# A four-block graph network on one Trainium2 core: its 125-partition loads, each issued as 112 partitions and 13

## The chip, the cores and the metric

The kernel runs on one core of a Trainium2 chip. TensorE (PE in the profile) multiplies, VectorE (DVE), ScalarE (ACT) and GpSimd (POOL) do the rest, and SyncE (SP) issues nearly all transfers. Transfers run on 16 DMA engines that the core's queues share. The metric is the device time in microseconds (us); lower is better.

## The reference, cut to what matters

The input is a graph of 3125 nodes with 128 features and 50000 edges. Four graph layers stand one behind the other, each with a layer norm and a relu ahead of it and a residual sum behind it:

```python
h = relu(layernorm(x)); x = x + attention(h, src, dst)                 # softmax over a node's edges, elu
h = relu(layernorm(x)); x = x + convolutions(h, edge_index)            # 3 normalised convolutions
h = relu(layernorm(x)); x = x + recurrent(h, edge_index)               # below
h = relu(layernorm(x)); x = x + bi_interaction(h, edge_index, edge_weight)

def recurrent(x, ...):                                                 # 5 layers of a gated recurrent unit
    h = pad(x, 256 columns)
    for l in range(5):
        agg = segment_sum((h @ W[l])[src], dst)
        gi, gh = agg @ w_ih.T + b_ih, h @ w_hh.T + b_hh
        r, z = sigmoid(gi_r + gh_r), sigmoid(gi_z + gh_z)
        h = (1 - z) * tanh(gi_n + r * gh_n) + z * h
    return relu(relu(concat(h, x) @ l0_w.T + l0_b) @ l1_w.T + l1_b)
```

## The kernel before

The 3125 nodes are 25 tiles (T) of 125 rows, so `P = 125` partitions are used wherever a partition is a node; 128 are used where a partition is a feature. The graph is held as a dense 3125 x 3125 table of edge counts, A, in SBUF. Columns are worked in seven chunks of 4, 4, 4, 4, 3, 3 and 3 tiles (up to 500 columns).

Attention goes over 49 steps, one for each pair of a chunk of rows and a chunk of columns. In each step DVE forms the logits (L1235) and weighs them with A (L1243), ACT takes the exponential (L1087), PE turns the tiles (L1189) and multiplies them with the normed features (L1169). Those features come in by `fetch` (L981), one transfer per step into a ring of three buffers; SP issues the load for step s+2 during step s. Behind each chunk of rows SP stores the new x (L992) and its normed form (L997) and loads the next residual (L987). Late in the stage three loads (L1027) bring the normed rows back for the first convolution: `early`, from the table xh1D. They are scaled into fp16 pairs (L1138 on ACT, L1310 on DVE) and multiplied with A by L1202.

The convolutions load the first residual back as one transfer of 1562.5 KB (L1361) and use it in their third layer.

The recurrent block has 5 layers of 7 chunks. L1768 multiplies the node states G (fp16 pairs, high and low part) with A: 50 matmuls for a chunk and a half of the features, 100 from the second layer on. L1793 computes the gates of the chunk before, ACT and DVE bend and mix them, L1754 turns the new state, and ACT (L1945) and DVE (L2033) split it into a pair. G itself is still being read by the rest of the layer, so the pairs of the first five chunks go to a table in HBM, hnD (L1684), and come back at the layer's end, once the last product has read G: first 16 tiles, HELD, in one transfer of 2000 KB (L1701, semaphore Ga_in), then 3 tiles in one of 375 KB (L1713, Gb_in). The pairs of the last two chunks are written straight into G. While the first transfer runs PE has the gates of chunk 5; then it waits for Ga_in, multiplies the 16 tiles for both halves (64 matmuls), computes the gates of chunk 6, and waits for Gb_in. SP works its list in program order: the 2000 KB load, the pair of chunk 4, the 375 KB load (which waits until that pair has landed), the states of chunk 5 (L1678), the old state of chunk 6 (L1673). There are four such layer changes.

GpSimd meanwhile adds the edge weights into a table WT in HBM by 391 indirect transfers of 128 entries each (L894), every one waiting until the one before it has landed. The last block multiplies by rows of that table: 25 tiles, each loaded in one transfer of 1562.5 KB over 128 partitions (L1736), with L1888; its residual comes back by L1722 (1562.5 KB over 125 partitions) and is added by L2077.

Of the kernel before, what the change touches and what calls it, by code (L numbers as in the profile page):

```python
# [7 lines left out]
P = 125  # L8
# [38 lines left out]
RP, RX = 3, 3  # L47
# [112 lines left out]
def twice_of(wcol):  # L160

    return wcol[:, 1, :].bitcast(f16).rearrange("p (r d) -> p r d", d=2)


# [738 lines left out]
def attention(nc, sem, PS, x, aW, xhD, x1D, xh1D, A, trow, ident, identh, col, scat_sems, scatD, WT, room, work, landed, split):  # L903
    with ExitStack() as c:
# [67 lines left out]
        with nc.Block() as block:  # L972
            @block.sync
            def _(sp):
                sp.dma_start(W[:], aW).then_inc(loaded, 16)

                def fetch(s):
                    g = steps[s][1]
                    if s >= RX:
                        sp.wait_ge(mm_r, cells_of(s - RX)[-1] + 1)  # L980
                    sp.dma_start(xh[:, s % RX, 0:len(segs[g]), :], xhD[:, segs[g][0]:segs[g][-1] + 1, :]).then_inc(xh_in[s % RX], 16)  # L981

# [24 lines left out]
                for s, (ch, g) in enumerate(steps):  # L1007
                    if s + 1 < len(steps):
                        if s == 0:
                            fetch(0)  # L1010
                            fetch(1)
                        if s + 2 < len(steps):
                            fetch(s + 2)
                    if s == 0:
                        residual(0)
                    if s % 2 and 18 + s // 2 < ZF:
                        clear(18 + s // 2)
                    if ch and g == 5:
                        stores(ch - 1)
                    if ch and g == 6:  # L1020
                        normed(ch - 1)
                        residual(ch)
                    for s_, lo, hi in GROUPS:
                        if s == over[s_]:
                            sp.wait_ge(l_r, units_to(s))
                            sp.wait_ge(xh_out, 16 * (CHUNK[hi - 1] + 1))
                            sp.dma_start(early[:, lo:hi, :], xh1D[:, lo:hi, :]).then_inc(landed[s_], 16)  # L1027
                stores(SC - 1)
# [38 lines left out]
            def _(act):  # L1067
# [71 lines left out]
                turned(SC - 1)  # L1139
                act.wait_ge(landed[0], 16)  # L1140
                highs(0, NQ)
                smooth(SC - 1)
                highs(NQ, 2 * NQ)
                act.wait_ge(landed[1], 16)
                highs(2 * NQ, 4 * NQ)
                act.wait_ge(landed[2], 16)
                highs(4 * NQ, FIRST[SC - 1])
# [5 lines left out]
            def _(pe):  # L1153
# [8 lines left out]
                def product(e):  # L1162
                    ch, j = cell_list[e]
                    s = ch * SC + CHUNK[j]
                    pe.wait_ge(xh_in[s % RX], 16 * (s // RX) + 16)
                    if ch >= 2 and j == 0:
                        pe.wait_ge(hT_r, ch - 1)
                    pe.wait_ge(ev_r, e + 1)
                    nc.tensor.matmul(PS[ch % 2][:, 0:width(e)], xh[:, s % RX, j - FIRST[CHUNK[j]], :], PT[:, e % RP, 0:width(e)],  # L1169
                                     start=(j == 0), stop=(j == T - 1)).then_inc(mm_r, 1)  # L1170
# [39 lines left out]
            def _(dve):  # L1210
# [90 lines left out]
                for lo in range(0, T, NQ):  # L1301
                    hi = min(T, lo + NQ)
                    dve.wait_ge(hi_r, hi)
                    for s_, first_, _ in GROUPS:
                        if first_ == lo:
                            dve.wait_ge(landed[s_], 16)
                    if hi > FIRST[SC - 1] >= lo:
# [6 lines left out]
def convolutions(nc, sem, PS, cW, cB, scat_sems, scatD, WT, x1D, x2D, hTD, xhTD, A, ident, identh, col, feat, work, landed, split):  # L1314


    with ExitStack() as c:
# [33 lines left out]
        with nc.Block() as block:  # L1351
# [6 lines left out]
            def _(sp):  # L1358
                sp.wait_ge(agg_r, B0)
                sp.wait_ge(landed[4], 16 * SC)  # L1360
                sp.dma_start(x2, x1D).then_inc(x1_in, 16)  # L1361

# [128 lines left out]
            def _(dve):  # L1491
# [39 lines left out]
                def total(s):  # L1531
# [4 lines left out]
                    if s >= B0:  # L1536
                        u = x2[:, tiles_of(s), :]
                        dve.wait_ge(x1_in, 16)
                        dn(V_.tensor_tensor(u, u, v, ALU.add))
                        spread(u, s, 1)  # L1540
# [31 lines left out]
def recurrent(nc, sem, PS, bih, bhh, l0b, l1b, b1, b2, out, scat_sems, scatD, WT, VD, whhD, l0D, l1D, w12D, x2D, xhTD, hnD, hTD,  # L1572
# [5 lines left out]
    with ExitStack() as c:  # L1578
# [5 lines left out]
        G = feat  # L1584
# [69 lines left out]
        with nc.Block() as block:  # L1654
# [5 lines left out]
            def _(sp):  # L1660
# [30 lines left out]
                for l in range(GL):  # L1691
# [3 lines left out]
                    for ch in range(2, SC):  # L1695
                        state(l, ch - 1)
                        if ch == SC - 1:
                            sp.wait_ge(agg_r, l * SC + SC)
                            if l < GL - 1:
                                sp.wait_ge(st_out, 16 * stored(l, KEPT - 1, 1))  # L1700
                                sp.dma_start(G[:, 0:HELD], hnD[:, 0:HELD]).then_inc(Ga_in, 16)  # L1701
                            else:
# [8 lines left out]
                        if ch == SC - 1 and l < GL - 1:  # L1711
                            sp.wait_ge(st_out, 16 * stored(l, KEPT, 0))
                            sp.dma_start(G[:, HELD:first[KEPT]], hnD[:, HELD:first[KEPT]]).then_inc(Gb_in, 16)  # L1713
                        states_out(l, ch - 1)
# [6 lines left out]
                dense(2)  # L1721
                sp.dma_start(x3[:], x2D).then_inc(x3_in, 16)  # L1722
                sp.dma_start(W[:].rearrange("p a b -> p (a b)"), w12D).then_inc(x3_in, 16)
# [21 lines left out]
            def _(pe):  # L1745
# [58 lines left out]
                for l in range(GL):  # L1804
# [8 lines left out]
                    e = 2 * (l * SC + KEPT)  # L1813
                    pe.wait_ge(Ga_in, 16 * (l + 1))
                    for half in range(2):
                        add(l + 1, 0, half, 0, HELD)
                    turn(l, SC - 2, 1)
                    gates(l, SC - 1)
                    pe.wait_ge(Gb_in, 16 * (l + 1))
                    pe.wait_ge(lo_r, e + 2)  # L1820
# [93 lines left out]
                for j in range(JOINT, T):  # L1914
                    pe.wait_ge(w_in[j % RING], 16 * (j // RING) + 16)
                pe.wait_ge(x3_in, 64)
                for ch in range(SC):
# [99 lines left out]
            def _(dve):  # L2017
# [51 lines left out]
                dn = Done(dve, chain)  # L2069
                dve.wait_ge(x3_in, 64)  # L2070
                dn(V_.tensor_tensor(bsum[:], bb[:, 0], bb[:, 1], ALU.add))
# [81 lines left out]
```

## Time and profile before

| | |
|---|---|
| median of 3 runs | 2316.76 us (2313.5 to 2317.67) |
| profiled execution, its own time | 2314.51 us |
| its span, first to last instruction | 2312.7 us |
| PE busy | 2150.6 us, 93% |
| DVE, ACT, POOL busy | 996.9, 772.9, 669.5 us |
| HBM read and written | 100.38 and 83.17 MB, 79 GB/s over the span |

The span is cut into 40 slices of 57.8 us. A digit is the busy share in tenths, PEclk the granted TensorE clock in tenths of full speed, DMA the mean busy share of the 16 DMA engines:

```profile
PE   5899798998899995989999999999999999999998
DVE  8699799999644463331212111211121211113303
PEclk9999756999999997999999999999999999999999
DMA  6200272445211123332222322223222322125783
```

The attention is slices 5 to 10, the convolutions 11 to 15, the recurrent block 15 to 36, the last block the rest. PE is nearly always busy in the recurrent block, which has more than half of the time, and the DMA engines are mostly idle there. A queue row names the engine that issues with a q (SPq), and a transfer's own duration is not in its issue row: the row tells when it was issued, and the row of what waited for it when it had landed.

### The profile page before, as it was taken

To read this page: it belongs to the slowest core of one execution; us is meant where nothing else is said; L and a number is where in the kernel's file an instruction comes from. 1 tells how busy PE (TensorE), PEld (TensorE's weight loads), DVE (VectorE), ACT (ScalarE), POOL (GpSimd) and SP (SyncE) were. 2 spreads that over 40 slices of the span, in tenths; PEclk is the share of its full clock that TensorE was granted. 3 is DMA by queue.
4 is the path that set the end of the run, shared out by engine and by line. 5 is a ranking of instruction groups with operands and counts; after the bars stand their busy time and mean duration, and the time that the engine had idled before them with its cause. 6 is when DMAs were issued, how large, how long until landed. Compare 5 with 4: busy or idle time off the path is not lost.

```text
span 2312.7 us, 27747 instructions
## 1 busy us (share of the span) xinstructions
PE 2150.6 (93%) x9972; PEld 1202.8 (52%) x9973; DVE 996.9 (43%) x2800; ACT 772.9 (33%) x1417; POOL 669.5 (29%) x495
## 2 busy tenths in 40 slices
PE   5899798998899995989999999999999999999998
PEld 3455486555455543444455544564445544455545
DVE  8699799999644463331212111211121211113303
ACT  3688687988723332220111111111111111112200
POOL 3000001011144443434444344433444344441000
PEclk9999756999999997999999999999999999999999
DMA  6200272445211123332222322223222322125783
GB/s 181 79 9 9 81 243 67 161 145 187 107 9 1 29 36 86 58 82 47 32 45 38 71 39 37 36 60 66 27 32 47 76 34 32 18 38 145 274 305 133
DMA packets 185931, 185.25 MB, mean 80 GB/s; under 512 B 110527, under 2 KB 172819, under 8 KB 181854
## 3 DMA queue, kind: packets, MB, share of 16 engines
q1 hardware_dynamic: 123372, 176.69, 23.3%
q0 software_dynamic: 56752, 1.28, 7.2%
q10 hardware_dynamic: 5681, 5.62, 0.7%
q8 instruction: 76, 1.25, 0.2%
q14 instruction: 50, 0.41, 0.1%
HBM read 100.38 MB, written 83.17 MB: 79 GB/s over the span
## 4 chain that ended last, share of the span: by engine, by line
PE 57%; DMA 3%; DVE 1%; ACT 0%; issue 0%; DVEq 0%
PE banks L1768 26%; PE banks L1793 22%; PE banks L1888 6%; DMA room<-hnD 3%; PE banks L1846 1%; PE banks L1754 1%; PE banks L1907 0%; PE banks L1855 0%; DVE HN L2056 0%; DVE banks L2051 0%; ACT banks L1966 0%; DVE HN L2053 0%; PE banks L1863 0%; PE banks L1871 0%; DVE big L2114 0%
## 5 line engine op out<-in xcount | busy, mean ns | idle before, releaser
L894 POOL DMA_INDIRECT WT<-lists x321 | 497.1, 1548 | 719.9 <-DMA WT<-lists 712.4
L1768 PE MATMUL banks<-big,room 125*128 125x500 f16 (+1 forms) x3150 | 606.2, 353 | 20.1 <-DMA room<-hnD 15.9
L1768 PEld LDWEIGHTS banks<-big,room 125*128 125x128 f16 x3150 | 306.4, 97 | 310.1 <-DMA room<-hnD 16.7
L1793 PE MATMUL banks<-aT,V 128*128 128x500 f32 (+1 forms) x756 | 296.4, 538 | 3.0 <-DVE HN L2056 3.0
L1793 PE MATMUL banks<-H,U 128*128 128x500 f32 (+1 forms) x732 | 292.4, 540 | 0.6 <-issue 0.5
L1793 PEld LDWEIGHTS banks<-aT,V 128*128 128x128 f32 x756 | 143.1, 190 | 145.0 <-issue 97.2
L2044 DVE SCALAR_TENSOR_TENSOR HN<-banks,bh,HN 128x500 f32<-128x500 f32 (+1 forms) x70 | 47.7, 682 | 367.6 <-ACT HN L1964 344.7
L1793 PEld LDWEIGHTS banks<-H,U 128*128 128x128 f32 x732 | 137.0, 190 | 125.9 <-issue 90.1
L1964 ACT ACTIVATE HN<-banks,bs 128x500 f32<-128x500 f32 (+1 forms) x70 | 44.3, 633 | 372.3 <-PE banks L1793 372.3
L1169 PE MATMUL banks<-room,work 125*128 125x500 f32 (+1 forms) x350 | 154.7, 553 | 8.6 <-ACT room L1094 6.7
L894 POOL DMA_INDIRECT WT<-work x70 | 109.7, 1567 | 141.4 <-DMA WT<-work 137.8
L2033 DVE SCALAR_TENSOR_TENSOR stg<-banks,stg 125x512 f16<-125x512 f32 (+1 forms) x40 | 26.4, 659 | 279.1 <-ACT stg L1945 279.1
L859 PE MATMUL banks<-ohp,ohs 128*125 128x500 f16 x471 | 132.5, 391 | 13.2 <-DVE ohp L773 8.2
L773 DVE TENSOR_SCALAR ohp<-pairs,wcol 128x500 f16<-128x500 f16 x471 | 135.3, 344 | 0.0
L1888 PE MATMUL banks<-big 125*128 125x500 f32 (+1 forms) x350 | 134.6, 543 | 0.0
L1412 PE MATMUL banks<-big,work 125*128 125x500 f16 (+1 forms) x650 | 128.7, 356 | 0.3 <-PEq L972 0.3
L1087 ACT ACTIVATE work<-work,mx 125x500 f32<-125x500 f32 (+1 forms) x175 | 117.4, 671 | 26.5 <-DVE work L1235 24.5
L1966 ACT ACTIVATE banks<-banks,bs 128x500 f32<-128x500 f32 (+1 forms) x70 | 42.5, 607 | 241.0 <-PE banks L1793 241.0
L1235 DVE SCALAR_TENSOR_TENSOR work<-room,mx 125x500 f32<-125x500 f32 (+1 forms) x175 | 118.4, 677 | 5.5 <-PE banks L1189 4.8
L2051 DVE TENSOR_TENSOR banks<-banks,H 128x500 f32<-128x500 f32 (+1 forms) x68 | 43.0, 633 | 179.7 <-ACT banks L1966 179.7
L1945 ACT ACTIVATE stg<-banks 125x512 f16<-125x512 f32 (+1 forms) x40 | 22.8, 570 | 283.1 <-PE banks L1754 283.1
L1243 DVE SCALAR_TENSOR_TENSOR work<-work,big 125x500 f32<-125x500 f32 (+1 forms) x175 | 108.0, 617 | 7.2 <-ACT work L1087 6.4
(308 smaller groups left out, 2424.2 us busy)
## 6 DMA issues: line engine op xcount, KB each, us to landing
big<-WT SPq DMA_DIRECT2D x25, 1562.5 KB, 8.1
WT<-zero SPq DMA_DIRECT2D x39, 980.0 KB, 9.0
hTD<-HN SPq DMA_DIRECT2D x40, 250.0 KB, 2.2
hnD<-stg SPq DMA_DIRECT2D x32, 250.0 KB
room<-hnD SPq DMA_DIRECT2D x4, 2000.0 KB
H<-hTD SPq DMA_DIRECT2D x16, 500.0 KB, 4.9
work<-xhD SPq DMA_DIRECT2D x28, 250.0 KB
hTD<-HN SPq DMA_DIRECT2D x30, 187.5 KB, 2.3
```

The source lines that it names most:

```text
L773: last = V_.tensor_scalar(ohp[:, w % 2, k], pairs[:], slot(w)[:, k:k + 1], None, ALU.is_equal)
L859: last = nc.tensor.matmul(PS[w % 2][0:P, 0:WC], ohs[:, w % 2, k, 0:P], ohp[:, w % 2, k], start=(k == 0), stop=(k == SPAN - 1))
L894: nc.gpsimd.indirect_dma_start(out=WT, out_offset=bass.IndirectOffsetOnAxis(ap=lists[:, 0, t - first:t - first + 1], axis=0), in_=lists[:, ...
L1087: nc.scalar.activation(slot(s, q)[:, 0:w], slot(s, q)[:, 0:w], ACT.Exp, bias=mx[:, 2, FIRST[ch] + q:FIRST[ch] + q + 1]).then_inc(e_r, 1)
L1169: nc.tensor.matmul(PS[ch % 2][:, 0:width(e)], xh[:, s % RX, j - FIRST[CHUNK[j]], :], PT[:, e % RP, 0:width(e)], start=(j == 0), stop=(j == ...
L1235: V_.scalar_tensor_tensor(slot(s, q)[:, 0:w], trow[:, cols(g)], lift[:, FIRST[ch] + q:FIRST[ch] + q + 1], half[:, s % 2, 0:w], ALU.add, AL ...
L1243: V_.scalar_tensor_tensor(slot(s, q)[:, 0:w], slot(s, q)[:, 0:w], 2.0, A[:, a, cols(g)], ALU.min, ALU.mult, accum_out=part[:, a, g:g + 1]) ...
L1412: nc.tensor.matmul(PS[s % 2][:, 0:w], g[:, j, part, :], A[:, j, ch * CH:ch * CH + w], start=(j == 0 and part == 0), stop=False)
L1768: last = nc.tensor.matmul(SUMS[s % 2][half][:, 0:wid(ch)], rows_, A[:, j, cols(ch)], start=(j == 0 and part == 0), stop=(j == T - 1 and pa ...
L1793: last = nc.tensor.matmul(PS[bank][:, 0:w], wt_[:, kt, g:g + 128], v[:, kt, 0:w], start=(n == 0), stop=(n == len(terms) - 1))
L1888: return nc.tensor.matmul(PS[ch][:, 0:w], xc[:, j, :], wt[0:P, j % RING, ch * CH:ch * CH + w], start=(j == 0), stop=(j == T - 1))
L2044: V_.scalar_tensor_tensor(n, PS[3][:, 0:w], bh[:, 4 + hf:5 + hf], n, ALU.add, ALU.mult).then_inc(state_r, 1)
```

## The change

A helper issues a load as two transfers on the same queue, partitions 0 to 111 and 112 to 124, each adding 16 to the semaphore, and every wait on such a semaphore counts 32 where it counted 16:

```diff
+def in_two(eng, to, of, arrived):
+
+    for a in (slice(0, 112), slice(112, P)):
+        eng.dma_start(to[a], of[a]).then_inc(arrived, 16)
...
-                    sp.dma_start(xh[:, s % RX, 0:len(segs[g]), :], xhD[:, segs[g][0]:segs[g][-1] + 1, :]).then_inc(xh_in[s % RX], 16)
+                    in_two(sp, xh[:, s % RX, 0:len(segs[g]), :], xhD[:, segs[g][0]:segs[g][-1] + 1, :], xh_in[s % RX])
...
-                            sp.dma_start(early[:, lo:hi, :], xh1D[:, lo:hi, :]).then_inc(landed[s_], 16)
+                            in_two(sp, early[:, lo:hi, :], xh1D[:, lo:hi, :], landed[s_])
...
-                sp.dma_start(x2, x1D).then_inc(x1_in, 16)
+                in_two(sp, x2, x1D, x1_in)
...
-                                sp.dma_start(G[:, 0:HELD], hnD[:, 0:HELD]).then_inc(Ga_in, 16)
+                                in_two(sp, G[:, 0:HELD], hnD[:, 0:HELD], Ga_in)
...
-                            sp.dma_start(G[:, HELD:first[KEPT]], hnD[:, HELD:first[KEPT]]).then_inc(Gb_in, 16)
+                            in_two(sp, G[:, HELD:first[KEPT]], hnD[:, HELD:first[KEPT]], Gb_in)
...
-                sp.dma_start(x3[:], x2D).then_inc(x3_in, 16)
+                in_two(sp, x3[:], x2D, x3_in)
...
-                    pe.wait_ge(Ga_in, 16 * (l + 1))
+                    pe.wait_ge(Ga_in, 32 * (l + 1))
```

That makes 124 transfers of 62: 49 of the attention's features, 3 of `early`, 1 of the convolutions' residual, 4 and 4 of G, 1 of the last residual. The stores (L992, L997, L1684) and the loads of x in the attention (L987) stay as one transfer over 125 partitions.

SP's queue at one layer change, before; `room` is the buffer of G, `stg` that of the pairs, and H and HN are the old and new state:

```order
L1673 DMA H<-hTD 128x2x375 [waits g_hn_out,g_state_r,g_gate_r]
L1701 DMA room<-hnD 125x8192 [waits g_st_out,g_agg_r]
L1684 DMA hnD<-stg 125x6x128 [waits g_lo_r]
L1713 DMA room<-hnD 125x1536 [waits g_st_out]
L1678 DMA hTD<-HN 128x375 [waits g_state_r] x2
```

The same place now (L168 is the helper's line):

```order
L1679 DMA H<-hTD 128x2x375 [waits g_hn_out,g_state_r,g_gate_r]
L168 DMA room<-hnD 112x8192 [waits g_st_out,g_agg_r]
L168 DMA room<-hnD 13x8192
L1690 DMA hnD<-stg 125x6x128 [waits g_lo_r]
L168 DMA room<-hnD 112x1536 [waits g_st_out]
L168 DMA room<-hnD 13x1536
L1684 DMA hTD<-HN 128x375 [waits g_state_r] x2
```

Nothing has changed its place; each load has its second part right behind it, without a wait of its own. The second place is the end of the attention on SP's queue, before, where `room` is the buffer of `early`:

```order
L1027 DMA room<-xh1D 125x1024 [waits a0_xh_out,a0_l_r]
L992 DMA x1D<-work 125x384 [waits a0_x1_r]
L997 DMA xh1D<-work 125x384 [waits a0_xh_r]
L987 DMA work<-in_x_dram 125x3x128 [waits early_x1_out,a0_xh_r]
L1027 DMA room<-xh1D 125x768 [waits a0_xh_out,a0_l_r]
```

And now:

```order
L168 DMA room<-xh1D 112x1024 [waits a0_xh_out,a0_l_r]
L168 DMA room<-xh1D 13x1024
L998 DMA x1D<-work 125x384 [waits a0_x1_r]
L1003 DMA xh1D<-work 125x384 [waits a0_xh_r]
L993 DMA work<-in_x_dram 125x3x128 [waits early_x1_out,a0_xh_r]
L168 DMA room<-xh1D 112x768 [waits a0_xh_out,a0_l_r]
L168 DMA room<-xh1D 13x768
```

Here too only the loads of `early` are doubled; the two stores and the load of x between them keep their place and their shape.

## Rows read from the trace of the kernel before

**Rows 1.** The page: chain that ended last, shares of the span by line.
```profile
PE banks L1768 26%; PE banks L1793 22%; PE banks L1888 6%; DMA room<-hnD 3%; PE banks L1846 1%; PE banks L1754 1%; PE banks L1907 0%; PE banks L1855 0%; DVE HN L2056 0%; DVE banks L2051 0%; ACT banks L1966 0%; DVE HN L2053 0%; PE banks L1863 0%; PE banks L1871 0%; DVE big L2114 0%
```

**Rows 2.** Waits: engine, line waited for: us in total, times, longest.
```profile
PE banks L1768 <- DMA room<-hnD: 15.9, 4, 8.9
...
PEld banks L1169 <- DMA work<-xhD: 2.2, 4, 0.9
DVE work L1235 <- PE banks L1189: 4.8, 11, 0.7
```

**Rows 3.** First layer change in order: start us, us, engine, line, [idle before <-releaser].
```profile
1021.59 0.28 SPq L1701 DMA_DIRECT2D room<-hnD  x1
...
1023.04 0.27 SPq L1684 DMA_DIRECT2D hnD<-stg  x1
...
1039.46 15.95 PE L1768 MATMUL banks<-big,room 125*128 125x500 f16 x64 [8.90 <-DMA room<-hnD]
...
1041.66 0.26 SPq L1713 DMA_DIRECT2D room<-hnD  x1
1041.97 0.82 SPq L1678 DMA_DIRECT2D hTD<-HN  x2
...
1048.66 0.32 SPq L1673 DMA_DIRECT2D H<-hTD  x1
```

**Rows 4.** The other three layer changes, same columns: matmuls behind the transfer.
```profile
1301.39 13.71 PE L1768 MATMUL banks<-big,room 125*128 125x500 f16 x64 [2.48 <-DMA room<-hnD]
...
1567.85 2.50 PE L1768 MATMUL banks<-big,room 125*128 125x500 f16 x11 [2.46 <-DMA room<-hnD]
...
1833.93 2.29 PE L1768 MATMUL banks<-big,room 125*128 125x500 f16 x10 [2.09 <-DMA room<-hnD]
```

**Rows 5.** Stretches: engines busy, then granted clock, DMA share, GB/s.
```profile
1030.00:1034.00 4.00, 0.56 (x4) 0.30 (x2) 2.02 (x4) 1.82 (x4) 1.55 (x1) 0.97 0.31 131
1039.00:1044.00 5.00, 4.54 (x11) 1.62 (x12) 0.00 (x0) 0.00 (x0) 2.48 (x2) 0.50 0.50 106
2140.00:2152.00 12.00, 12.00 (x49) 7.54 (x48) 7.62 (x41) 6.91 (x16) 0.00 (x0) 1.00 1.00 418
```

**Rows 6.** End of attention, columns as rows 3.
```profile
605.72 0.29 SPq L1027 DMA_DIRECT2D room<-xh1D  x1
606.05 0.34 SPq L992 DMA_DIRECT2D x1D<-work  x1
...
610.55 0.25 SPq L997 DMA_DIRECT2D xh1D<-work  x1
...
614.68 0.92 PE L1177 MATMUL banks<-room 128*125 128x128 f32 x6 [0.56 <-ACT room L1100]
...
615.39 0.28 SPq L987 DMA_DIRECT2D work<-in_x_dram  x1
...
616.99 0.56 DVE L1258 TENSOR_TENSOR work<-banks,den 125x384 f32<-125x384 f32 x1 [6.76 <-DMA xh1D<-work]
...
619.51 0.36 DVE L1266 TENSOR_SCALAR room<-room 125x384 f32<-125x384 f32 x1 [1.97 <-DMA work<-in_x_dram]
...
623.20 12.90 PE L1202 MATMUL banks<-big,work 125*128 125x500 f16 x50 [7.60 <-DVE work L1310]
```

**Rows 7.** Attention as one stretch, columns as rows 5.
```profile
369.00:616.00 247.00, 223.58 (x1029) 140.39 (x1028) 227.16 (x618) 218.05 (x436) 32.88 (x54) 0.97 0.44 153
```

**Rows 8.** Last scatter, the residual and the first weights, columns as rows 3.
```profile
2114.27 1.55 POOL L894 DMA_INDIRECT WT<-lists  x1 [5.54 <-DMA WT<-lists]
...
2128.07 0.69 DVE L2077 TENSOR_TENSOR big<-big,banks 125x512 f32<-125x512 f32 x1 [12.32 <-PE banks L1863]
...
2135.92 1.38 SPq L1736 DMA_DIRECT2D big<-WT  x3
```

**Rows 9.** The line of the scatters, all 391.
```profile
DMA to landing us min/median/max: 2.8/3.0/11.7
```

**Rows 10.** Start of the last product, columns as rows 3.
```profile
2160.47 6.98 PE L1888 MATMUL banks<-big 125*128 125x500 f32 x14
```

More of the change, by code:

```diff
@@ L1139, in _ @@
                 turned(SC - 1)
-                act.wait_ge(landed[0], 16)
+                act.wait_ge(landed[0], 32)
                 highs(0, NQ)
@@ L1143, in _ @@
                 highs(NQ, 2 * NQ)
-                act.wait_ge(landed[1], 16)
+                act.wait_ge(landed[1], 32)
                 highs(2 * NQ, 4 * NQ)
-                act.wait_ge(landed[2], 16)
+                act.wait_ge(landed[2], 32)
                 highs(4 * NQ, FIRST[SC - 1])
@@ L1164, in product @@
                     s = ch * SC + CHUNK[j]
-                    pe.wait_ge(xh_in[s % RX], 16 * (s // RX) + 16)
+                    pe.wait_ge(xh_in[s % RX], 32 * (s // RX) + 32)
                     if ch >= 2 and j == 0:
@@ L1305, in _ @@
                         if first_ == lo:
-                            dve.wait_ge(landed[s_], 16)
+                            dve.wait_ge(landed[s_], 32)
                     if hi > FIRST[SC - 1] >= lo:
@@ L1537, in total @@
                         u = x2[:, tiles_of(s), :]
-                        dve.wait_ge(x1_in, 16)
+                        dve.wait_ge(x1_in, 32)
                         dn(V_.tensor_tensor(u, u, v, ALU.add))
@@ L1818, in _ @@
                     gates(l, SC - 1)
-                    pe.wait_ge(Gb_in, 16 * (l + 1))
+                    pe.wait_ge(Gb_in, 32 * (l + 1))
                     pe.wait_ge(lo_r, e + 2)
@@ L1915, in _ @@
                     pe.wait_ge(w_in[j % RING], 16 * (j // RING) + 16)
-                pe.wait_ge(x3_in, 64)
+                pe.wait_ge(x3_in, 80)
                 for ch in range(SC):
@@ L2069, in _ @@
                 dn = Done(dve, chain)
-                dve.wait_ge(x3_in, 64)
+                dve.wait_ge(x3_in, 80)
                 dn(V_.tensor_tensor(bsum[:], bb[:, 0], bb[:, 1], ALU.add))
```

## The prediction

> **What bounds the kernel now.** I read the chain that ended last first, since it says which work sets the end. It is PE's: the products with A and the gates, and among them one transfer, the load of G at a layer change, with 3% of the span [rows 1]. The waits say what that transfer really costs: PE stood before L1768 four times for it, 15.9 us in total, 8.9 at most [rows 2]. The chain shows some 18 us for each of the four, because it follows a transfer back to its issue; most of that lies beside the gates of chunk 5. Only the 15.9 us can be had back. I then read the layer changes in order of time. In the first the load is issued at 1021.59 and PE goes on at 1039.46, 17.9 us later, after 8.90 us of idleness [rows 3]. In the other three the gates have twice the terms and take longer, so the idleness is only 2.48, 2.46 and 2.09 us [rows 4].
>
> The stretches say why the load is slow. While it alone has the queue, the DMA engines are busy for 0.31 of their time and move 131 GB/s; while weights come in over 128 partitions, the share is 1.00 and the rate 418 GB/s [rows 5]. 131 / 418 is 0.313, and 5 of 16 engines are 0.3125: the load over 125 partitions runs on five engines at the full speed of each. Five is the largest number up to 16 that divides 125, and 16 the largest that divides 128. If the number of engines follows from that, 112 partitions get 16 engines and 13 get 13.
>
> The page "DMA: Bandwidth & Descriptors" of the Trainium skill says just this under "Why a DMA increments its semaphore by 16 and not by 1": a transfer uses the largest number of engines, up to 16, that divides the slowest dimension of both sides. The share of 0.31 agrees; that 112 gives 16, no run here has shown yet.
>
> **The load of G.** 2000 KB are 2.048 MB; at 131 GB/s they take 15.6 us, and 17.9 less 15.6 leaves 2.2 us of fixed time with rounding. Now each of 13 engines has 8 of the 125 rows and three have 7, against 25 rows on each of five. At 418 GB/s that is 5.0 us (8/7.8 of 4.9). With the 2.2 us and 0.3 for the second issue, as long as the first's 0.28 [rows 3], the load lands 7.5 us after its issue. In the first layer change that is 1029.1; PE comes to it at 1039.46 - 8.90 = 1030.56, so 1.5 us are to spare. In the other three the wait is the last 2.1 to 2.5 us [rows 4] of about the same 17.9, so PE comes some 15.5 us after the issue and 8 us are to spare. All four waits go: **15.9 us**. For the unknown rate the ends are 131 GB/s, where nothing is won, and 418; I take 418, as both are loads from HBM in rows of more than 12 KB. At 250 GB/s it would land after 10.7 us, still too early to matter in three layer changes, and 1.7 us too late in the first.
>
> **The clock behind the first wait.** The 64 matmuls behind the first wait take 15.95 us, the same 64 in the second change 13.71 [rows 3, 4]. From 1039 to 1044 the granted clock is 0.50, its level of 1.2 GHz [rows 5], after PE had stood for 8.90 us. Behind the waits of 2.48 us no such loss shows. Without the long wait the 64 should take 13.71: **2.2 us** (0 to 2.2).
>
> **What is late next at a layer change.** The pair of chunk 4 (L1684) is still one store on five engines and queues behind the load; then it lands some 2 us after it, near 1031, and the 375 KB load, issued at 1041.66 before [rows 3], goes out there, about 10 us earlier. PE needs it only after the 64 products and the gates of chunk 6, past 1050. The new states (L1678) follow at 1032.6, when DVE has them, in place of 1041.97. They took 6.7 us until the old state of chunk 6 could be issued (1048.66) and L1793 could go on at about 1055.4, right behind the products: at most the same 6.7 gives an issue at 1039.3. The load is 187.5 KB over 128 partitions, 0.192 MB / 418 = 0.5 us and 2.2 fixed, so it lands at 1042.0, while PE comes at 1030.56 + 13.71 = 1044.3. Two microseconds are to spare; the other end is the 6.8 us it may have taken before (no wait stood there), 1046.1 and 1.8 too late. I cost this at nothing; if it fails, 1 to 2 us of the first change are lost.
>
> **The end of the attention.** Here DVE stands 6.76 us for the store of xh1D (L997), and 1.97 for the load of x (L987) [rows 6]. Both are behind the 500 KB load of `early` of 605.72 on the same five engines: 0.512 MB at 131 GB/s are 3.9 us, and 1.2 at 418. So what queues behind it lands 2.7 us earlier. The store alone needs 0.192 MB / 131 = 1.5 us and 2.2 fixed; issued at 610.55 it lands by 614.3 if nothing is ahead. Then L1258 waits for PE instead, whose L1177 ends at 614.68 + 0.92 = 615.60: 1.3 us earlier than 616.99. The load of x waits for the store of x1 (606.05), which then lands near 611 or 612, so it is issued near 612 and not at 615.39, and needs 4.1 us (619.51 - 615.39): 616. The next DVE instruction L1266 then follows the exponential, 0.6 + 0.6 us behind L1258, at 616.8 and not 619.51: **2.7 us**, which L1310 and PE's L1202 (idle 7.60 us for it) pass on. The ends are 0 and 3.3 us (1.3 + 1.97).
>
> **The attention's steps.** 49 loads become pairs. PE waits for them four times, 2.2 us in total [rows 2], and DVE is busy for 227 of 247 us [rows 7]: DVE sets the pace, and of its waits on PE (4.8 us in eleven) only a part can stem from a late load. I take 0, with 4.8 as the upper end.
>
> **What the change adds.** 62 further issues of 0.28 us on SP are 17 us, but SP's rows are 0.3 us long with gaps of many us between them [rows 3, 6]; what stands behind a pair is 0.3 us later, and where that counts it is in the sums above. The residual of the convolutions and that of the last block have no waiter on the path: L2077 waits 12.32 us for PE, not for its load [rows 8]. The scatters of GpSimd are a chain of their own and get nothing taken away but delay. The last one starts at 2114.27, and the slowest of all needed 11.7 us to land [rows 8, 9], so 2126 at worst. The first weights are issued at 2135.92 and used at 2160.47 [rows 8, 10], 24.6 us later, where the 1.6 MB need 3.8 us and the fixed 2.2. With everything 21 us earlier they could go out as late as 2133 without being missed: the scatters do not become the bound.
>
> **Sum.** 15.9 + 2.2 + 2.7 = 20.8 us. The profiled execution took 2314.51 us itself (span 2312.7 and 1.8 around it), so 2293.7. The median of the runs is 2.2 us above the profiled one, which by the same difference gives 2296.0. I take 2295.
>
> **Rivals.**
> *The pair is no faster than the one.* If 131 GB/s were what this pattern of rows gets from HBM and not the five engines, the pair would take 15.6 us in all and 0.3 more: four times 0.3 on 2316.76, so 2318. For it: nothing in the trace shows a load over 112. Against it: a share of 0.31 of engine time; engines held up by HBM would show busy and slow. 6%. The same page, under "Rules for kernel authors", advises against two transfers to disjoint partition halves, since both spread over the same 16 engines and serialize. It would give this rival's time; row 5 shows the premise of all 16 engines not met by 125 partitions.
> *A part only.* The load lands 1.7 us late in the first change or the old state of chunk 6 does, and the end of the attention gives nothing, being held by PE's L1177 and the exponential: 20.8 less 2.7 less 1.7 to 4, so 14 to 16 us, 2299 to 2303. For it: margins of 1 to 1.5 us in the first change. 15%.
> *The attention's steps gain too.* Of the 4.8 us of DVE's waits 2 to 4.8 go: 2289 to 2293. Against it: the feature loads are seldom waited for. 14%.
> *Slower: a feature pair is late at each step.* SP issues both parts only when a buffer of the ring is free. Should the pair land 0.6 us later than the single load (0.3 for the issue, 0.3 for 13 further rows behind a clearing of WT) and all 49 steps wait for it, 29 us come against 18: 2326. It decides once the four late loads of today become more than 30. For it: four are late already; against: five-engine transfers are the slow ones. 4%.
>
> **Chances.** The forecast has 61%, with 2292.5 to 2299 as its own range. About 0.2%, 4.6 us, is what a measurement of this kernel can tell from no change. The forecast, the part and the larger gain are all faster, 0.90; the first rival is no change, 0.06; the last slower, 0.04. The range 2289 to 2303 leaves out the first and the last rival and a little on either side.
>
> **What the profile of the changed kernel would show.** No wait of PE for room<-hnD, or one under 2 us in the first layer change alone; DMA at full share for some 5 us behind each issue; granted clock 1.00 behind the first; 64 products in 13.7 us; the 375 KB load issued 10 us earlier after the large one; DVE's wait for xh1D in the attention's end at 5.4 us or less and gone for x. The prediction is wrong if the share stays at 0.31 behind the issue, if PE stands as long for Gb, H or V in place of G, or if waits for work<-xhD grow.

## The result, and the profile after

| | before | after |
|---|---|---|
| median | 2317.20 us (2313.50 to 2317.67, 4 runs) | 2296.63 us (2294.20 to 2300.83, 4 runs) |
| ratio | | 0.9917, 95% interval 0.9898 to 0.9936 |
| profiled execution, its span | 2314.51, 2312.7 us | 2300.83, 2299.0 us |

The kernel is faster by 0.8%. The predicted 2295 is near the median, but its largest term, the load of G, was sized wrong, as the trace shows. The profiled execution of after is the slowest of its four, 4.2 us above their median, and that of before is 2.7 below its own. So the traces differ by 13.7 us of span where the medians differ by 20.6.

The page's chain, which [rows 1] answers to, has the transfer at 0% for 3%:

```profile
PE banks L1774 26%; PE banks L1799 24%; PE banks L1894 6%; PE banks L1852 1%; PE banks L1760 1%; DMA room<-hnD 0%; PE banks L1913 0%; PE banks L1861 0%; DVE HN L2062 0%; DVE banks L2057 0%; ACT banks L1972 0%; DVE HN L2059 0%; PE banks L1869 0%; PE banks L1877 0%; DVE big L2120 0%
```

The waits of the kernel after (us in total, times, longest; columns as [rows 2]) have one for the load of G:

```profile
DVE work L1241 <- PE banks L1195: 4.8, 11, 0.7
...
PE banks L1774 <- DMA room<-hnD: 2.3, 1, 2.3
```

Before it was 15.9 us in four waits. The line of the weight loads (PEld) for work<-xhD, 2.2 us before, is gone, and DVE's 4.8 us in eleven waits on PE are what they were [rows 2]. The first layer change, as in [rows 3] (start, us, engine, line, [idle before]):

```profile
1020.83 0.78 SPq L168 DMA_DIRECT2D room<-hnD  x2
1022.28 0.27 SPq L1690 DMA_DIRECT2D hnD<-stg  x1
1032.13 15.39 PE L1774 MATMUL banks<-big,room 125*128 125x500 f16 x64 [2.33 <-DMA room<-hnD]
1033.81 0.74 SPq L168 DMA_DIRECT2D room<-hnD  x2
1034.60 0.83 SPq L1684 DMA_DIRECT2D hTD<-HN  x2
1038.59 0.32 SPq L1679 DMA_DIRECT2D H<-hTD  x1
...
1290.87 13.70 PE L1774 MATMUL banks<-big,room 125*128 125x500 f16 x64
```

From issue to use are 11.3 us (17.9 before). The last row is the second change: no idleness, and none in the third and fourth. The stretches of the first load (columns as [rows 5]) say where the predicted 5.0 us at 418 GB/s went:

```profile
1021.00:1023.00 2.00, 2.00 (x9) 1.25 (x8) 0.56 (x1) 0.49 (x1) 0.95 (x1) 1.00 0.65 131
1023.00:1025.00 2.00, 2.00 (x8) 1.19 (x7) 1.15 (x2) 0.62 (x2) 0.00 (x0) 1.00 1.04 279
1025.00:1027.00 2.00, 1.80 (x6) 0.76 (x4) 1.30 (x4) 1.18 (x3) 0.00 (x0) 1.00 1.04 303
1027.00:1029.00 2.00, 1.69 (x6) 1.06 (x7) 1.41 (x3) 0.42 (x1) 0.00 (x0) 1.00 1.01 246
...
1033.00:1035.00 2.00, 2.00 (x7) 0.72 (x6) 0.00 (x0) 0.00 (x0) 1.09 (x1) 0.62 0.28 15
```

The share went from 0.31 to about 1.0: all 16 engines work. (A packet counts in the stretch in which it starts, so a short stretch can show a little more than 1.) But they move 246 to 303 GB/s, which is 15 to 19 for an engine; the five engines of before had 131 / 5 = 26 each. The last row is the clock behind the wait: 0.62 of full speed, where I expected 1.00.

The end of the attention, against [rows 6]:

```profile
606.55 0.75 SPq L168 DMA_DIRECT2D room<-xh1D  x2
607.35 0.29 SPq L998 DMA_DIRECT2D x1D<-work  x1
610.90 0.25 SPq L1003 DMA_DIRECT2D xh1D<-work  x1
612.89 0.28 SPq L993 DMA_DIRECT2D work<-in_x_dram  x1
...
615.02 0.92 PE L1183 MATMUL banks<-room 128*125 128x128 f32 x6 [0.56 <-ACT room L1106]
616.04 0.56 DVE L1264 TENSOR_TENSOR work<-banks,den 125x384 f32<-125x384 f32 x1 [5.47 <-PE banks L1183]
617.18 0.36 DVE L1272 TENSOR_SCALAR room<-room 125x384 f32<-125x384 f32 x1 [0.59 <-ACT room L1110]
620.87 12.20 PE L1208 MATMUL banks<-big,work 125*128 125x500 f16 x50 [4.93 <-DVE work L1316]
```

Neither wait of DVE names a transfer any more: L1264 waits for PE and L1272 for the exponential. The first row is the load of `early` that the rest queues behind; the load of x goes out at 612.89 and not at 615.39.

### The profile page after: what moved, and what is told of

Its sections match the earlier page's. It is cut to its first block, busy times and chain, and to the rows that moved or that the text cites. A ratio compares the mean times of both kernels' runs of the same rounds, so it can differ in the third digit from the quotient of the medians.

```text
span 2299.0 us, 27809 instructions
## 1 busy us (share of the span) xinstructions
PE 2152.8 (94%) x9972; PEld 1204.6 (52%) x9973; DVE 996.6 (43%) x2800; ACT 772.3 (34%) x1417; POOL 668.7 (29%) x495
## 3 DMA queue, kind: packets, MB, share of 16 engines
q0 software_dynamic: 56752, 1.28, 7.2%
q8 instruction: 76, 1.25, 0.2%
## 4 chain that ended last, share of the span: by engine, by line
PE 59%; DVE 1%; DMA 0%; ACT 0%; issue 0%; SPq 0%; DVEq 0%
PE banks L1774 26%; PE banks L1799 24%; PE banks L1894 6%; PE banks L1852 1%; PE banks L1760 1%; DMA room<-hnD 0%; PE banks L1913 0%; PE banks L1861 0%; DVE HN L2062 0%; DVE banks L2057 0%; ACT banks L1972 0%; DVE HN L2059 0%; PE banks L1869 0%; PE banks L1877 0%; DVE big L2120 0%
## 5 line engine op out<-in xcount | busy, mean ns | idle before, releaser
L1799 PE MATMUL banks<-aT,V 128*128 128x500 f32 (+1 forms) x756 | 296.9, 539 | 3.0 <-DVE HN L2062 3.0
L1799 PE MATMUL banks<-H,U 128*128 128x500 f32 (+1 forms) x732 | 292.4, 540 | 0.5 <-issue 0.5
L1799 PEld LDWEIGHTS banks<-aT,V 128*128 128x128 f32 x756 | 143.5, 191 | 145.5 <-issue 98.2
L1799 PEld LDWEIGHTS banks<-H,U 128*128 128x128 f32 x732 | 137.0, 190 | 125.8 <-issue 90.2
L865 PE MATMUL banks<-ohp,ohs 128*125 128x500 f16 x471 | 133.6, 394 | 12.6 <-DVE ohp L779 7.5
L1418 PE MATMUL banks<-big,work 125*128 125x500 f16 (+1 forms) x650 | 130.3, 359 | 0.3 <-PEq L978 0.3
L1195 PEld LDWEIGHTS banks<-ident,work 125*125 125x125 f32 x625 | 82.2, 192 | 57.4 <-DVE work L1249 28.7
```

What stands on the lines that cost most here:

```text
L865: last = nc.tensor.matmul(PS[w % 2][0:P, 0:WC], ohs[:, w % 2, k, 0:P], ohp[:, w % 2, k], start=(k == 0), stop=(k == SPAN - 1))
L1195: last = nc.tensor.transpose(bank(e)[0:P, q * P:(q + 1) * P], slot(s, q)[:, n * P:(n + 1) * P], ident[0:P, 0:P])
L1418: nc.tensor.matmul(PS[s % 2][:, 0:w], g[:, j, part, :], A[:, j, ch * CH:ch * CH + w], start=(j == 0 and part == 0), stop=False)
L1799: last = nc.tensor.matmul(PS[bank][:, 0:w], wt_[:, kt, g:g + 128], v[:, kt, 0:w], start=(n == 0), stop=(n == len(terms) - 1))
```

## The experiments

Two things were open: which part of the change brings what, and why 16 engines moved G at two thirds of the speed that five had each. In all of them "landed" is the time from the issue of the large load to PE's first use, where PE waits for it.

### Only the loads of G

```diff
 # before.py with in_two, and:
-sp.dma_start(G[:, 0:HELD], hnD[:, 0:HELD]).then_inc(Ga_in, 16)
+in_two(sp, G[:, 0:HELD], hnD[:, 0:HELD], Ga_in)      # Gb alike, waits 32
```

> Only the two loads of G at a layer change are pairs; the other 54 loads stay single. Theory A (the gain is where it was predicted): PE's waits for room<-hnD shrink from 15.9 us to about 2.3 as in the changed kernel, the end of the attention stays as before (L1258 waits 6.8 us for the store of xh1D), and the time is 14 to 16 us below the kernel before, so near 2302. Rival B (the gain of 20 us has other sources than the layer changes, such as the attention's 49 loads): less than 10 us.

Measured: 2300.73 us (2296.02 to 2304.45, 6 runs) against 2314.56, ratio 0.9935 (0.9923 to 0.9947): 15 us, between 12 and 18 (the medians themselves differ by 13.8). That is theory A; rival B, less than 10 us, falls. The layer change looks as in after, and the waits of the attention's end remain:

```profile
1035.75 15.39 PE L1774 MATMUL banks<-big,room 125*128 125x500 f16 x64 [2.45 <-DMA room<-hnD]
```
```profile
DVE work L1264 <- DMA xh1D<-work: 7.5, 1, 7.5
```

### All but the loads of G

The reverse: after.py with L1707, L1719 and their waits as before.

> The reverse: G's loads single as before, the other 54 loads pairs. Theory A: PE's waits for room<-hnD are 15 to 16 us as before, and only the end of the attention gives 2.7 to 3 us; the time is 2 to 4 us below before. Rival B: 6 us or more. Rival C (the 49 pairs of the attention cost something): 0 or above before.

Measured: 2311.74 us (2308.60 to 2316.09, 11 runs) against the same 2314.56, ratio 0.9989 (0.9980 to 0.9998): 2.5 us, between 0.5 and 4.6, again as in theory A. PE's four waits for G are back (15.5 us in total), the transfers' waits in the attention are gone. So 15 us are G's and 2.5 the rest's; together 17.5, within the interval of the whole change (0.9917 of 2317.2: 19.2 us, 14.8 to 23.6).

### G cut elsewhere: 100 + 25 and 124 + 1

```diff
-in_two(sp, G[:, 0:HELD], hnD[:, 0:HELD], Ga_in)
+in_two(sp, G[:, 0:HELD], hnD[:, 0:HELD], Ga_in, 100)      # or 124
```

> The changed kernel with G's loads cut at 100 partitions: 100 and 25 in place of 112 and 13. Theory A (the number of engines is the largest divisor up to 16: 10 for 100, 5 for 25): five engines carry 10 + 5 = 15 rows, 15/25 of 15.6 us and 2.6 fixed: about 12 us from the issue to PE's start in the first layer change, so a wait of about 3 us there and none in the others. Rival B (any pair is as good as another, it is the second transfer that helps): the same 11.3 us as with 112 and 13.

> The changed kernel with G's loads cut at 124 partitions: 124 and 1. Theory A: 124 goes over 4 engines with 31 rows each (124 = 4 x 31), so the load takes 31/25 of 15.6 us and more, 22 to 23 us from the issue; PE waits about 13.5 us in the first change and about 7 in each other, 34 in all, and the kernel is slower than the one before by 10 to 20 us. Rival B (a pair as such helps): waits as with 112 and 13, 2.3 us in all.

Measured: 2304.88 us for 100 + 25, landed after 15.8 us, a wait of 6.8. For 124 + 1 it was 2365.53 us, slower than before: four waits, 64.8 us in total. Stretches during the load and the row of PE, of 100 and then of 124:

```profile
1026.00:1029.00 3.00, 2.49 (x9) 1.30 (x8) 2.10 (x5) 1.64 (x3) 0.00 (x0) 1.00 0.64 175
...
1038.12 15.04 PE L1774 MATMUL banks<-big,room 125*128 125x500 f16 x64 [6.84 <-DMA room<-hnD]
```
```profile
1025.00:1030.00 5.00, 2.00 (x9) 1.18 (x7) 2.81 (x6) 1.82 (x4) 0.00 (x0) 1.00 0.25 66
...
1049.12 16.10 PE L1774 MATMUL banks<-big,room 125*128 125x500 f16 x64 [22.12 <-DMA room<-hnD]
```

The shares are 0.64 and 0.25, so 10 and 4 of 16 engines: the number of engines is the largest divisor up to 16 of the part that is moving, as for 125 (0.31) and 112 (1.0). That bears out the part of theory A that counts the engines, and rival B falls: the second part alone does not help. But each engine has 17.5 and 16.5 GB/s, not 26, so both loads were later than expected: 15.8 us for some 12, and 31.1 for 22 to 23. That four engines have 16.5 each, 66 in all, excludes HBM's total rate, or that of 16 engines, as what holds them back.

### The table and the buffer of 128 rows

The pairs, their table in HBM and G's destination get three further rows, which DVE sets to zero once in the buffer of the pairs, and both loads of G are one transfer again. The stores of the pairs go over 128 partitions too:

```diff
-    hnD = dram("hnD", (P, T, 2, S2), f16)
+    hnD = dram("hnD", (LANE, T, 2, S2), f16)
...
-        stg = sb("stg2", [P, NQ, 2, 128], f16)
+        wide = sb("stg2", [128, NQ, 2, 128], f16)
+        stg = wide[0:P]
...
-                    sp.dma_start(hnD[...], stg[:, 0:rows[ch]]).then_inc(st_out, 16)
+                    sp.dma_start(hnD[...], wide[:, 0:rows[ch]]).then_inc(st_out, 16)
...
-                                in_two(sp, G[:, 0:HELD], hnD[:, 0:HELD], Ga_in)
+                                sp.dma_start(wide_G[:, 0:HELD], hnD[:, 0:HELD]).then_inc(Ga_in, 16)
```

> The changed kernel, but G's table in HBM and the buffer of the pairs have 128 rows (the last three zero), and both the stores of pairs and the two loads of G are single transfers over 128 partitions. In the changed kernel the pair of 112 and 13 moved only 246 to 303 GB/s at full share. Theory A (what slows it is the cut that 112 rows over 16 engines make, 7 rows each, or the second transfer behind the first): 128 rows go at the 418 GB/s of the weights, 5.0 us and 2.2 fixed, 7.3 us from the issue, PE does not wait in the first change and the time is 2 to 4 us below the changed kernel. Rival B (16 engines on this table, whose rows are 25.6 KB apart, get no more than some 280 GB/s from HBM): 10 to 11 us as with the pair.

Measured: 2291.33 us (2289.16 to 2293.75, 4 runs) against 2316.57, ratio 0.9890 (0.9874 to 0.9907): 25.5 us, between 21.5 and 29. Its median is 5.3 us below that of after, where 2 to 4 were expected. The two were not timed side by side, and the intervals of their ratios overlap by 0.0009; their runs do not overlap (2289.16 to 2293.75, and 2294.20 to 2300.83). What of the 5.3 us is the faster load and what the faster stores, no run separates. SP, PE and the stretches:

```profile
1019.58 0.32 SPq L1709 DMA_DIRECT2D room<-hnD  x1
1021.03 0.37 SPq L1692 DMA_DIRECT2D hnD<-stg  x1
1027.86 0.32 SPq L1721 DMA_DIRECT2D room<-hnD  x1
1028.38 13.70 PE L1776 MATMUL banks<-big,room 125*128 125x500 f16 x64
...
1023.00:1025.00 2.00, 2.00 (x8) 1.20 (x7) 1.36 (x4) 1.07 (x2) 0.00 (x0) 1.00 1.05 426
```

426 GB/s at the same full share, 27 for an engine. The 375 KB load goes out 8.3 us after the large one, and it waits for the pair of chunk 4 between them, which queues behind the large one. PE takes G 8.8 us after the issue without a wait, and the 64 products take 13.70: this is the layer change that I had predicted for the pair. Theory B, that this table gives 16 engines no more than some 280 GB/s, falls.

### What slows an engine: the second transfer, or the store?

Three kernels: G over 125 partitions in one transfer with 3 further rows behind it (into partitions that nothing reads); 112, then 13 only once 112 has landed; and the pair, with the store of chunk 4 held back until it has landed:

```diff
+sp.dma_start(wide_G[P:128, 0:HELD], hnD[0:3, 0:HELD]).then_inc(Ga_in, 16)   # behind the single load
```
```diff
+sp.wait_ge(Ga_in, 32 * l + 16)                # between 112 and 13
```
```diff
+                            sp.wait_ge(Ga_in, 32 * (l + 1))
                         pairs_out(l, ch - 2, 1)
```

> The changed kernel, but the large load of G is again a single transfer over 125 partitions, with a second small one of 3 further rows (into partitions not used) right behind it. Theory C (a second transfer right behind slows the first): per engine the rate falls from 26 to 17 GB/s as with the cut at 124, and the load takes 25 us or more. Theory D (it is how the rows of the large transfer fall on the engines): 131 GB/s and 18 to 19 us as before.

> The changed kernel, but SP waits for the 112 partitions of the large load before it issues the 13. Theory C: the 112 alone run at about 418 GB/s, 1.835 MB in 4.4 us, so with 2.2 fixed the 13 are issued 7 us behind the 112. Theory D or B: 280 GB/s or less, 6.6 us and 2.2, so 9 us or more; then 13 rows follow in about 3 us, and PE's wait in the first change grows from 2.3 to 4 to 6 us.

> The changed kernel, but the store of the last pair (256-byte pieces, five engines), which ran beside the large load of G, is issued only when that has landed. Theory E (the store slows the load): the load at full share reaches about 400 GB/s and lands 7.5 to 8.5 us from the issue, with no wait of PE in the first change. Theories B and D: 10.5 to 11.3 us as before, PE waits about 2 us. The 375 KB load goes out about 3 us later than in the changed kernel, which nothing waits for.

Measured, one run each: 2321.26, 2300.27 and 2295.43 us. One stretch in the middle of the load, of each in this order:

```profile
1024.00:1028.00 4.00, 2.40 (x9) 1.46 (x9) 2.29 (x5) 1.84 (x5) 0.00 (x0) 1.00 0.32 131
```
```profile
1025.00:1027.00 2.00, 1.54 (x5) 0.57 (x3) 1.55 (x3) 1.18 (x3) 0.00 (x0) 1.00 1.01 287
```
```profile
1025.00:1027.00 2.00, 1.49 (x6) 0.98 (x6) 1.55 (x3) 0.57 (x1) 0.00 (x0) 1.00 1.18 287
```

A second transfer behind the single one leaves its engines at 26 GB/s. (It landed after 19.7 us, 1.9 more than before; 0.3 are its issue and 0.6 a further row at 26 GB/s, and 1.0 I can't place.) The 112 alone have 287 GB/s; the 13 were issued 9.0 us behind them, and PE waited 4.0 us, both as expected if the second transfer does no harm. The pair without the store has 287 GB/s too, and landed after 11.0 us against 11.3. Neither neighbour is the cause; the slow rate belongs to the 112 rows themselves.

### Whose rows meet: 120 + 5, 64 + 64, 112 + 16

What is left is how the rows of one transfer fall to the engines. The Trainium skill, in "SBUF — State Buffer" under "Door 1: The DMA port swizzle", gives a map: transfers enter SBUF by 16 ports, partitions come to ports in groups of four, and p and p + 32 of the same half have the same port. In "DMA: Bandwidth & Descriptors", "The descriptor swizzle", it says that 128 partitions are dealt out so that each engine writes one port. From the map I worked out how long the rows take if the engines get blocks of consecutive rows (7 each of 112, 8 each of 120), all start together, and engines that meet at a port share the 26 GB/s that one of them had before. The blocks, other than for the uncut 128, and the sharing are my assumptions. These estimates stand in the table below. Five of the eight loads had been timed by then, and the 26 GB/s come from the uncut 125 itself, so only three further cuts test the map: 120 + 5 from after, and 64 + 64 and 112 + 16 in the kernel with 128 rows, where each transfers the same bytes as the uncut one.

```diff
-sp.dma_start(wide_G[:, 0:HELD], hnD[:, 0:HELD]).then_inc(Ga_in, 16)
+in_two(sp, wide_G[:, 0:HELD], hnD[:, 0:HELD], Ga_in, 64, 128)      # or 112, 128
```

> As the changed kernel, but the two loads of G cut 120 + 5. Computes the same. By the largest divisor 120 partitions get 15 engines with 8 rows each. Three theories of why the cut rows moved at about 17 GB/s for each engine. P, shared ports: engines slow each other when the rows that they write at the same time enter SBUF by the same of its 16 ports. The page 'SBUF - State Buffer' of the Trainium skill, under 'Door 1: The DMA port swizzle', says that partitions come to ports in groups of four and that partition p and p+32 of the same half have one port. Rows written in step at 26 GB/s for a port would by that map take 7.5 us for 112 + 13 (measured: some 8.5), 13.2 for 100 + 25 (measured 13.6) and 15.7 for 125 (measured 15.6); for 120 + 5 engine i and engine i + 4 always meet, 12.6 us, so with the 2.5 us fixed the load lands 15.1 us after its issue, PE waits some 6 us in the first change, and the GB/s in the first microseconds are near 165 to 200 with 15 of 16 engines busy. R, rows for each engine: 8 rows each ran at 26 GB/s, so 391 GB/s, 5.2 us, 7.7 after the issue, no wait. S, a part of a tile: every load that is a slice runs at 17 GB/s for each engine, 255 GB/s, 8.0 us, 10.5 after the issue, a wait of 1.5 us.

> As the kernel with the pairs' table of 128 rows, but both loads of G cut 64 + 64. Computes the same; 2.1 MB as there. Uncut they landed 8.3 us after the issue or sooner, at up to 426 GB/s, with 8 rows for each engine. Cut, each half has 16 engines with 4 rows each, and engine i and i + 8 write partitions 32 apart. P (shared ports): 209 GB/s, 10.0 us, with 2.5 fixed 12.5 after the issue, near 1032; PE waits 3 to 4 us in the first change and in no other. S (a part of a tile): 272 GB/s, 7.7 us, 10.2 after the issue, a wait of 1.5. R or any theory by which 128 full rows are fast however cut: 7.5 after the issue, no wait. The Trainium skill's page 'DMA: Bandwidth & Descriptors' gives under 'The descriptor swizzle' the uncut 128 partitions to the engines so that each writes one port, and under 'Rules for kernel authors' calls two halves not worth it, as they serialize over the same 16 engines; it would make this equal to the uncut one.

> As the kernel with the pairs' table of 128 rows, but both loads of G cut 112 + 16. Computes the same. P and S: 7 rows each on 16 engines, then 1 each, 270 to 300 GB/s, 7.5 to 8 us and 2.5 fixed, 10 to 10.5 after the issue; a wait of 1.3 to 2.3 us in the first change, as with 112 + 13. That the full 128 rows of the table, and not the cut, made the difference: 426 GB/s, 7.5 after the issue, no wait.

Measured, one run each: 2296.93, 2294.48 and 2297.37 us. The issue and PE's row, of each in this order:

```profile
1016.60 0.70 SPq L168 DMA_DIRECT2D room<-hnD  x2
...
1030.27 15.03 PE L1774 MATMUL banks<-big,room 125*128 125x500 f16 x64 [4.70 <-DMA room<-hnD]
```
```profile
1015.03 1.16 SPq L168 DMA_DIRECT2D room<-hnD  x2
...
1027.43 15.39 PE L1776 MATMUL banks<-big,room 125*128 125x500 f16 x64 [3.42 <-DMA room<-hnD]
```
```profile
1020.41 0.79 SPq L168 DMA_DIRECT2D room<-hnD  x2
...
1032.00 13.71 PE L1776 MATMUL banks<-big,room 125*128 125x500 f16 x64 [2.62 <-DMA room<-hnD]
```

Landed after 13.7, 12.4 and 11.6 us. Expected from the shared ports were 15.1, 12.5 and 10 to 10.5 us, with waits of some 6, of 3 to 4 and of 1.3 to 2.3 us: 64 + 64 came as expected, 120 + 5 was 1.4 us sooner and 112 + 16 1.1 later. Less the 2.5 us of fixed time (2.2 where there is one transfer), beside the estimate:

| G's rows | engines | rows each | measured us | estimate from the port map |
|---|---|---|---|---|
| 128 uncut | 16 | 8 | at most 6.6 | 5.0 |
| 112 + 13 (after) | 16 | 7, 1 | 8.8 | 7.5 |
| 112 + 16 | 16 | 7, 1 | 9.1 | 7.5 |
| 64 + 64 | 16 | 4, 4 | 9.9 | 10.0 |
| 120 + 5 | 15 | 8, 1 | 11.2 | 12.6 |
| 100 + 25 | 10 | 10, 5 | 13.3 | 13.2 |
| 125 uncut (before) | 5 | 25 | 15.7 | 15.7 |
| 124 + 1 | 4 | 31, 1 | 28.6 | 37.7 |

64 + 64 tells most: the same 128 rows from the same table on the same 16 engines as the uncut load, and yet at least 3.6 us later (12.4 against 8.8), with a wait of 3.42 us where the uncut has none. That 128 rows and a table of 128 are enough, however the load is cut, falls with it, and with 112 + 16. That eight rows for an engine are enough falls with 120 + 5: 11.2 us and not 5.2. That every part of a tile goes at 17 GB/s for each engine (8.0 and 7.7 us for 120 + 5 and 64 + 64) is off by 3.2 and 2.2 us. The port map puts all eight in the order measured, and is within 1.6 us in seven; for 124 + 1, where by the map neighbours meet for most of their rows, it is a third too slow (37.7 for 28.6), which stays open.

How long a row takes tells the same without a fixed time in it. The profile counts a row of G as one packet, so the share times 16 engines times the length of the stretch, divided by the packets, is the mean time of a row (SP's queue: packets, MB, share of 16 engines). Before, from 1027 to 1037; after, from 1025 to 1028; 64 + 64, from 1022 to 1026:

```profile
q1 hardware_dynamic: 81, 1.33, 31.3%
```
```profile
q1 hardware_dynamic: 53, 0.87, 103.1%
```
```profile
q1 hardware_dynamic: 48, 0.79, 95.4%
```

That is 0.62, 0.93 and 1.27 us for a row: as if alone for the uncut load, half as long again for 112, and twice as long where by the map every row meets one other. In the packets of the first load the median is 0.63 us for 125 and for 128 uncut, 1.25 for 120 + 5 and 1.28 for 64 + 64. With 124 + 1 both kinds stand side by side, 44 rows under 0.66 us and 35 over 1.2. A fixed rate of 17 GB/s for whatever is cut would give 0.96 everywhere.

The two ends of a load are harder to tell apart: rows that lie 32 apart could also meet where they are read from HBM. One load in the same traces speaks against it. The residual of the convolutions comes from another table, whose rows of 12.8 KB lie half as far apart as those of G. Before, from 788 to 794, and after, from 782 to 784:

```profile
q1 hardware_dynamic: 60, 0.77, 30.5%
```
```profile
q1 hardware_dynamic: 44, 0.56, 99.7%
```

A row took 0.49 and 0.73 us, again half as long again. So the distance of the rows in HBM does not set the loss, but no run loads the same rows into other partitions. That rows of one transfer meet on the way into SBUF is the one explanation tried that fits; no view of the trace shows a port, so it is supported, not shown.

## Why the prediction was right or wrong

**The number of engines: right.** The share went from 0.31 to 1.0, and the cuts at 100 and 124 give 0.64 and 0.25.

**The rate of each engine: this step failed.** I took 418 GB/s from a load over 128 partitions for one over 112, "as both are loads from HBM in rows of more than 12 KB". The length of the row was not what decides. The 112 rows moved at 246 to 303 GB/s, the load landed after 11.3 us and not 7.5, and my remark on 250 GB/s (10.7 us, 1.7 late in the first change) describes what came: a wait of 2.33 us. In place of 15.9 us, 13.6 came back. I listed this under the rival of a part only, which also had the end of the attention give nothing; that half did not come.

**The clock behind the first wait: failed as a consequence.** 2.2 us were predicted, 15.95 down to 13.71. The 64 products took 15.39, so 0.56. The remaining wait of 2.33 us still had the slow level behind it (0.62 from 1033 to 1035). With 128 rows and no wait the clock stays at 1.00 and the products take 13.70: the term was sized rightly for a load in time. My remark that nothing is lost behind waits of 2.48 us was no rule: after 2.33 us it was lost here, behind 2.62 us with 112 + 16 it was not (13.71).

**What is late next: nothing, as predicted, though later.** The 375 KB load went out at 1033.81 and not 1031, the old state of chunk 6 at 1038.59 (predicted 1039.3 at the latest). No group of L1799 waits for either.

**The issue of a pair: mis-sized.** 0.74 to 0.78 us for two at a layer change, so 0.38 each against 0.28 [rows 3]. The 0.1 us more is inside the wait of 2.33 us; no other wait of the kernel after names a transfer that is now a pair.

**The end of the attention: right in its path.** The convolutions' L1418 starts at 633.84 where L1412 started at 636.86, 3.0 us earlier; 2.7 were predicted. L1272 starts 2.33 us earlier (619.51 to 617.18), though PE's L1183 is 0.34 later (614.68 to 615.02); relative to that the predicted 2.7. The rest is clock: 12.90 to 12.20 us for the first 50 products. The part alone, 2.5 us (0.5 to 4.6), agrees. The 418 GB/s that this sum used for the load of `early` were not reached either: the stretches from 607 to 609 and from 609 to 611 have 178 and 202 GB/s. Two other waits, PE's L1183 and the exponential, set the end, as I had put it.

**The attention's steps: 0, right.** I had misread a row: the 2.2 us in four waits [rows 2] are those of PEld, the weight loads. They are gone, but DVE's 4.8 us in eleven waits on PE stayed to the tenth: those waits had lain in time that PE had to spare.

**Rivals.** That the pair is no faster falls by the share of 1.0. The slower one needed more than 30 waits for features; there is none. (Its sum was off too: 29 us against 18 on 2316.76 make 2328, not 2326.) The scatters did not become the bound.

**The sum.** Predicted 20.8 us. In the traces 13.6 of the waits, 0.6 of the clock behind them and 3.0 of the attention's end are 17.2. The span has 13.7, and most of the difference is clock that was low elsewhere in this execution. Of the 3.0 us only 0.8 were left when the first load of G was issued (1021.59 and 1020.83): from 780 to 870, in the convolutions, the granted clock was 0.92 on average, against 0.96 at the same place before (783 to 873). The other place is 2083 to 2084:

```profile
2083.00:2084.00 1.00, 1.00 (x3) 0.59 (x2) 0.00 (x0) 0.00 (x0) 0.75 (x1) 0.50 0.91 274
```

The 48 products at that place took 17.08 us for 15.39 before. There is no such dip at that place before. The load was put 2.3 us and the clock 1.6 us too high, and the attention's end 0.3 too low; 17.2 and 20.6 both lie within the interval of 14.8 to 23.6 us. The parts timed alone, 15 and 2.5 us, give 17.5 and bear out the terms. That the medians' 20.6 meets the predicted 20.8 is therefore in part luck: the path and the number of engines were right, the rate of an engine was not.

**The rule on disjoint halves.** The Trainium skill's "DMA: Bandwidth & Descriptors", under "Rules for kernel authors", advises against two transfers over disjoint halves, as they serialize. For 125 partitions the trace disagrees: 15.7 us became 8.8. For 128 it agrees and more: 64 + 64 took 9.9 us, the uncut load at most 6.6.

## What to carry to other kernels

A DMA share that stands at a whole number of sixteenths while a load is waited for (0.31, 0.64 and 0.25 are 5, 10 and 4) tells the number of engines; look at the partition count first. Pad to 128 partitions rather than cut, where the rows behind can be written: one transfer at 426 GB/s against 246 to 303 for 112 + 13, and no further issue. In the time of this kernel padding led by 5.3 us, with intervals that just overlap. Take a rate only from a transfer with the same split of partitions, and divide it by the engines that are busy before it is used.

## What was unexpected of the hardware

An engine at full share moved 26 to 27 GB/s when 125 or 128 partitions went uncut, 15 to 19 at cuts of 112, 100 and 124, and 13 at 64 + 64 (16 KB in 1.27 us): the busy share does not tell the rate. One partition less than 125 in the first transfer (124 + 1) made the kernel 51 us slower than before, 2365.53 against 2314.56 us. And an uncut load of 128 partitions was beaten by neither of its two cuts, with as many engines and as many bytes.
